# Second attention of a token tower on one core: six score banks, score products in groups of four, keys and values in 64-row tiles

## The edit

Scores rotate through six banks instead of five, from block 1 on. The four score products of a block are issued as one group; from block 2 on the group waits once, until two masks of the block before are done. The queries of chunk 1 go ahead of the first scores, and its keys and values (for the state and the value products) directly behind them, in front of the loop. Keys and values are computed per half of the sequence in 64-row tiles with 64 rows of the weights, each half into a bank of its own, where before both halves came from one 128-row product with a block-diagonal weight. The fillers left in the loop (keys of chunk 1, two state updates) stand behind `spend(j)`; both state terms stand ahead of the last `spend`. The state steps on VectorE start two masks earlier.

```diff
--- before.py
+++ after.py
@@ -41,7 +41,7 @@
...
 VW = 2 * QH * (ROWS + DH)
-SCORE_BANKS = (1, 2, 3, 0, 4)
+SCORE_BANKS = (0, 4, 5, 1, 2, 3)
 
@@ -433,6 +433,14 @@
...
 
+        def score_bank(u):
+
+            return bank((1, 2, 3, 0)[u] if u < 4 else SCORE_BANKS[(u - 2) % len(SCORE_BANKS)])
+
+        def kv_bank(b):
+
+            return (4, 5, 6, 4)[b]
+
         def ids_bank(c):
@@ -524,7 +532,8 @@
...
             for b in range(4):
-                pool.wait_ge(d_kv_ready, b + 1)
+                if b % 2 == 0:
+                    pool.wait_ge(d_kv_ready, b + 2)
                 nc.gpsimd.tensor_tensor(kd_tok[:, 4 * b:4 * b + 4, :], kv_tok[:, 4 * b:4 * b + 4, 0:D],
@@ -784,11 +793,15 @@
...
 
-            def keys_values(b):
-
-                for j in (2 * b, 2 * b + 1):
-                    last = mm(ps[:, 5 if b else 4, (j % 2) * 2 * P:(j % 2 + 1) * 2 * P], hn[:, j * P:(j + 1) * P], W("dec_kv"))
-                last.then_inc(d_kv_ps, 1)
+            def keys_values(c):
+
+                for j in range(4 * c, 4 * c + 4):
+                    for half in range(HALVES):
+                        rows = slice(half * D, (half + 1) * D)
+                        last = mm(ps[:, kv_bank(2 * c + half), (j % 4) * P:(j % 4 + 1) * P], hn[rows, j * P:(j + 1) * P],
+                                  W("dec_kv")[rows, half * P:(half + 1) * P])
+                        if j % 4 == 3:
+                            last.then_inc(d_kv_ps, 1)
 
@@ -797,7 +810,7 @@
...
                     for half in range(HALVES):
-                        last = mm(ps[half * D:(half + 1) * D, 5, (u % NB) * D:(u % NB + 1) * D], kd_tok[:, n, :], kv_tok[:, n, D:2 * D])
+                        last = mm(ps[half * D:(half + 1) * D, 7, (u % NB) * D:(u % NB + 1) * D], kd_tok[:, n, :], kv_tok[:, n, D:2 * D])
                 last.then_inc(d_upd_ps, 1)
@@ -806,15 +819,17 @@
...
                 if u == 4:
-                    pe.wait_ge(d_kv_ready, 1)
-                    pe.wait_ge(v_heads_ready, 1)
+                    pe.wait_ge(d_kv_ready, 2)
+                    pe.wait_ge(d_scored, 3)
                 if u == 4 * (NB // 2):
...
                     pe.wait_ge(d_k_ready, 1)
-                if u >= len(SCORE_BANKS):
-                    pe.wait_ge(d_scored, u - len(SCORE_BANKS) + 1)
+                if u == 8:
+                    pe.wait_ge(d_kv_ready, 4)
+                if u >= 8 and r == 0:
+                    pe.wait_ge(d_scored, u - 2)
                 rows = slice(r * ROWS, (r + 1) * ROWS)
-                mm(bank(SCORE_BANKS[u % len(SCORE_BANKS)]), dk[rows, j * P:(j + 1) * P],
+                mm(score_bank(u), dk[rows, j * P:(j + 1) * P],
                    q_heads[rows, j, :, :].rearrange("p h t -> p (h t)"), tile_position=(r * ROWS, 0)).then_inc(d_scores, 1)
@@ -824,8 +839,10 @@
...
                         pe.wait_ge(v_heads_ready, 2)
+                        pe.wait_ge(d_kv_ready, 3)
                     else:
                         pe.wait_ge(v_heads_late, 2)
+                        pe.wait_ge(d_upd_ready, 2)
                 pe.wait_ge(d_scored, 4 * j + 4)
@@ -854,39 +871,35 @@
...
             keys_values(0)
+            hidden(1)
+            queries(1)
+
+            def scores(j):
+                for r in range(4):
+                    score(4 * j + r)
+
+            scores(0)
+            pe.wait_ge(d_kv_ready, 1)
+            pe.wait_ge(d_decayed, 1)
             keys_values(1)
-            hidden(1)
-            for r in range(4):
-                score(r)
-            queries(1)
             for j in range(NB):
                 if j + 1 < NB:
-                    score(4 * j + 4)
-                if j == 0:
-                    pe.wait_ge(d_kv_ready, 2)
-                    pe.wait_ge(v_heads_ready, 2)
-                    mm(bank(5), W("dec_k"), chunk(hn, 1)).then_inc(d_qk_ps, 1)
-                elif j == 1:
+                    scores(j + 1)
+                if j == NB - 1:
+                    state_terms(0)
+                    state_terms(1)
+                spend(j)
+                if j == 1:
+                    pe.wait_ge(d_decayed, 2)
+                    mm(bank(7), W("dec_k"), chunk(hn, 1)).then_inc(d_qk_ps, 1)
+                elif j == 2:
+                    pe.wait_ge(d_kd_ready, 4)
                     pe.wait_ge(d_k_ready, 1)
-                    keys_values(2)
-                elif j == 2:
-                    pe.wait_ge(d_kv_ready, 3)
-                    keys_values(3)
+                    update_half(0)
                 elif j == 3:
-                    pe.wait_ge(d_kv_ready, 4)
-                    pe.wait_ge(d_kd_ready, 4)
-                    update_half(0)
-                elif j == 4:
                     pe.wait_ge(d_upd_ready, 1)
                     update_half(1)
-                elif j == NB - 1:
-                    state_terms(0)
-                if j + 1 < NB:
-                    for r in range(1, 4):
-                        score(4 * j + 4 + r)
-                spend(j)
             project(0)
-            state_terms(1)
             project(1)
@@ -1083,37 +1096,40 @@
...
 
-                act.wait_ge(d_qk_ps, 2 * c + 1)
+                act.wait_ge(d_qk_ps, (1, 3)[c])
                 for h in range(QH):
...
 
+            def tiles_of(t, b):
+
+                return t[:, 8 * (b // 2):8 * (b // 2) + 8, :].rearrange("p (j h) w -> p j h w", h=HALVES)[:, :, b % 2, :]
+
             def keys_values(b):
...
                     act.wait_ge(v_heads_ready, b + 1)
-                A_(kv_tok[:, 4 * b:4 * b + 4, :], bank(5 if b else 4).rearrange("p (n w) -> p n w", w=P), ACT.Copy).then_inc(d_kv_ready, 1)
+                A_(tiles_of(kv_tok, b), bank(kv_bank(b)).rearrange("p (n w) -> p n w", w=P), ACT.Copy).then_inc(d_kv_ready, 1)
 
...
                 act.wait_ge(d_kv_ready, b + 1)
-                A_(v_heads[:, 4 * b:4 * b + 4, :].rearrange("p n (h w) -> p n h w", h=HEADS)[:, :, :, 0:DH],
-                   kv_tok[:, 4 * b:4 * b + 4, D:2 * D].rearrange("p n (h d) -> p n h d", h=HEADS), ACT.Copy).then_inc(v_heads_late, 1)
+                A_(tiles_of(v_heads, b).rearrange("p j (h w) -> p j h w", h=HEADS)[:, :, :, 0:DH],
+                   tiles_of(kv_tok, b)[:, :, D:2 * D].rearrange("p j (h d) -> p j h d", h=HEADS), ACT.Copy).then_inc(v_heads_late, 1)
 
             heads(0)
-            keys_values(0)
-            keys_values(1)
+            for b in range(4):
+                keys_values(b)
             heads(1)
+            act.wait_ge(pool_zeroed, 3)
+            spread_values(2)
+            spread_values(3)
             act.wait_ge(d_qk_ps, 4)
-            A_(chunk(dk, 1), bank(5), ACT.Copy).then_inc(d_k_ready, 1)
-            act.wait_ge(pool_zeroed, 3)
-            for b in (2, 3):
-                keys_values(b)
-                spread_values(b)
+            A_(chunk(dk, 1), bank(7), ACT.Copy).then_inc(d_k_ready, 1)
             for k in range(2):
                 act.wait_ge(d_upd_ps, k + 1)
-                A_(updates[:, k * NB:(k + 1) * NB, :], bank(5).rearrange("p (n d) -> p n d", d=D), ACT.Copy).then_inc(d_upd_ready, 1)
+                A_(updates[:, k * NB:(k + 1) * NB, :], bank(7).rearrange("p (n d) -> p n d", d=D), ACT.Copy).then_inc(d_upd_ready, 1)
             for c in range(NCH):
@@ -1423,8 +1439,9 @@
...
                 dve.wait_ge(d_kv_ps, b + 1)
-                V.tensor_copy(v_heads[:, 4 * b:4 * b + 4, :].rearrange("p n (h w) -> p n h w", h=HEADS)[:, :, :, 0:DH],
-                              bank(4 + b).rearrange("p (n w) -> p n w", w=P)[:, :, D:2 * D].rearrange("p n (h d) -> p n h d", h=HEADS)) \
+                own = v_heads[:, 0:8, :].rearrange("p (j h) w -> p j h w", h=HALVES)[:, :, b, :]
+                V.tensor_copy(own.rearrange("p j (h w) -> p j h w", h=HEADS)[:, :, :, 0:DH],
+                              bank(kv_bank(b)).rearrange("p (j w) -> p j w", w=P)[:, :, D:2 * D].rearrange("p j (h d) -> p j h d", h=HEADS)) \
                     .then_inc(v_heads_ready, 1)
@@ -1433,17 +1450,17 @@
...
                     dve.wait_ge(d_spent, u // 4 - 1)
-                TT(scored[u % 8], bank(SCORE_BANKS[u % len(SCORE_BANKS)]), decay[:, 4 * g:4 * g + 4, :].rearrange("p h t -> p (h t)"),
+                TT(scored[u % 8], score_bank(u), decay[:, 4 * g:4 * g + 4, :].rearrange("p h t -> p (h t)"),
                    ALU.mult).then_inc(d_scored, 1)
...
                     order.did(V.memset(state[:, 0, :], 0.0))
-                for k in range(2 * u - 40, min(2 * u - 38, NT - 1)) if u >= 20 else []:
+                for k in range(2 * u - 36, min(2 * u - 34, NT - 1)) if u >= 18 else []:
                     if k % NB == 0:
...
                     order.did(STT(state[:, k + 1, :], state[:, k, :], block_decay[:, 0:1], updates[:, k, :], ALU.mult, ALU.add))
-                if u == 2 * NT - 5:
+                if u == 2 * NT - 6:
                     order.wait()
```

## The program it belongs to

```python
def _lightning_attn(q, k, v, slopes):       # 8 heads of 8, blocks of CHUNK = 128 tokens
    ...
    mask = jnp.where(diff >= 0, jnp.exp(-s * diff), 0.0)[None]
    ...
    def step(S, xs):
        qi, ki, vi = xs
        scores = jnp.einsum('bhcd,bhed->bhce', qi, ki) * mask
        intra = jnp.einsum('bhce,bhed->bhcd', scores, vi)
        inter = jnp.einsum('bhcd,bhde->bhce', qi * q_dec, S)
        S_new = blk * S + jnp.einsum('bhcd,bhce->bhde', ki * k_dec, vi)
        return (S_new, intra + inter)
    ...
...
qkv = (x @ w_qkv).reshape(b, l, 3, h, d)
...
out = o.transpose(0, 2, 1, 3).reshape(b, l, c) @ w_proj + b_proj
```

## Baseline

| | |
|---|---|
| median of 3 runs | 538.25 us (536.74 to 538.54) |
| profiled execution, its own time | 536.17 us |
| its span | 534.0 us |
| PE busy | 471.1 us (88%) |
| DVE busy | 337.4 us (63%) |
| ACT busy | 332.2 us (62%) |
| POOL busy | 150.7 us (28%) |
| second attention, from the first query product to the last projection | 430.80 to 473.19 us of the span |

### One profiled run, no edit

How to read it: one execution, slowest core, us unless ns; L and a number is a source line. 1 busy time by engine, 2 the same in 40 slices (tenths; PEclk the granted TensorE clock), 3 DMA queues, 4 the chain that set the end, 5 groups by cost and what they waited for, 6 DMA issues and landing times.

```text
span 534.0 us, 9647 instructions
## 1 busy us (share of the span) xinstructions
PE 471.1 (88%) x2864; PEld 291.4 (55%) x2864; DVE 337.4 (63%) x892; ACT 332.2 (62%) x888; POOL 150.7 (28%) x157
## 2 busy tenths in 40 slices
PE   2699989888789789787899999999999999988995
PEld 2443435542432533532789898898989745553221
DVE  2267643552642733624898999989999756834574
ACT  1034664347546455465999999999999771035453
POOL 5700303000000000000577676777777511000000
PEclk9999999979989889789999999999999999898899
DMA  6468100000000000000000000000000000000721
GB/s 248 111 184 263 45 2 0 1 17 1 15 17 15 0 17 15 0 0 1 1 0 0 0 0 0 0 0 0 0 0 0 0 1 2 2 0 1 185 56 41
DMA packets 13329, 16.59 MB, mean 31 GB/s; under 512 B 3120, under 2 KB 12144, under 8 KB 13056
## 3 DMA queue, kind: packets, MB, share of 16 engines
q1 hardware_dynamic: 12656, 15.00, 10.1%
q10 hardware_dynamic: 144, 1.22, 0.6%
q0 software_dynamic: 512, 0.13, 0.2%
HBM read 15.70 MB, written 0.66 MB: 31 GB/s over the span
## 4 chain that ended last, share of the span: by engine, by line
issue 45%; PE 22%; POOL 21%; DVE 4%; ACT 3%; DMA 2%; POOLq 1%; ACTq 0%
PE ps L535 22%; POOL f_rstd_sb L524 18%; POOL ids L506 3%; DMA ids<-id_table,idx 1%; ACT squares L977 1%; POOL wide L516 1%; DVE space L1158 1%; ACT logs L982 1%; DMA idx<-token_idx 1%; POOLq L523 1%; DVE x L1152 0%; DVE space L1152 0%; POOLq L521 0%; DVE act_h L1152 0%; DVE space L1155 0%
## 5 line engine op out<-in xcount | busy, mean ns | idle before, releaser
L524 POOL TENSOR_TENSOR f_rstd_sb<-f_sumsq,minus_half 128x4 f32<-128x4 f32 x120 | 120.8, 1007 | 210.3 <-DVE f_sumsq L1390 210.3
L535 PE MATMUL ps<-ct,space 128*128 128x128 f32 x480 | 89.6, 310 | 4.2 <-ACT space L1072 1.6
L1158 DVE SCALAR_TENSOR_TENSOR space<-ps,f_c_gain,space 128x128 f32<-128x128 f32 x240 | 73.2, 347 | 17.8 <-ACT space L1062 10.9
L535 PEld LDWEIGHTS ps<-ct,space 128*128 128x128 f32 x480 | 66.7, 188 | 16.9 <-ACT space L1072 10.3
L535 PE MATMUL ps<-f_w,space 128*128 128x128 f32 x480 | 73.2, 275 | 0.0
L1072 ACT ACTIVATE space<-space 128x128 f32<-128x128 f32 x240 | 68.2, 310 | 2.8 <-DVE space L1158 0.4
L535 PEld LDWEIGHTS ps<-f_w,space 128*128 128x128 f32 x480 | 63.1, 192 | 0.0
L1067 ACT ACTIVATE f_squares<-ps 128x128 f32<-128x128 f32 x240 | 61.5, 277 | 0.3 <-PE ps L535 0.3
L1062 ACT ACTIVATE space<-ps,f_c 128x256 f32<-128x256 f32 x120 | 55.3, 461 | 3.8 <-PE ps L535 1.2
L761 PE MATMUL ps<-ct,space 128*128 128x128 f32 x240 | 52.1, 299 | 1.2 <-DVE space L1152 1.2
L1152 DVE TENSOR_TENSOR space<-ps,f_rstd_sb 128x256 f32<-128x256 f32 x120 | 49.8, 415 | 0.8 <-POOL f_rstd_sb L524 0.8
(11 more groups left out here) (238 smaller groups left out, 706.7 us busy)
## 6 DMA issues: line engine op xcount, KB each, us to landing
space<-id_dram SPq DMA_DIRECT2D x5, 768.0 KB, 6.3
wide<-share_dram SPq DMA_DIRECT2D x12, 256.0 KB, 6.5
wide<-id_dram SPq DMA_DIRECT2D x3, 768.0 KB, 11.1
ct<-consts ACTq DMA_DIRECT2D x1, 1192.0 KB, 5.9
wt<-weights SPq DMA_DIRECT2D x1, 1150.0 KB, 8.6
la<-layer_a SPq DMA_DIRECT2D x4, 225.5 KB, 2.6
lb<-layer_b SPq DMA_DIRECT2D x4, 194.5 KB, 2.4
space<-id_dram SPq DMA_DIRECT2D x3, 256.0 KB, 4.3
```

Source lines behind the costliest of these rows:

```text
L524: nc.gpsimd.tensor_tensor(f_rstd_sb[:, g, :], f_sumsq[:, g, :], minus_half[:, :], ALU.pow).then_inc(f_rstd, 1)
L535: return nc.tensor.matmul(o, l, r, start=start, stop=stop, **kw)
L1158: return V.scalar_tensor_tensor(out=o, in0=a, scalar=s, in1=b, op0=op0, op1=op1)
```

## On the chip

The kernel now needs 1.2% less time.

The changed kernel takes 531.67 us (median of 4 runs, 528.64 to 534.13) against 537.5 for the kernel before beside it; the ratio is 0.9878 (95% interval 0.9839 to 0.9917). Timed again unaltered, it took 529.55 us against 537.7, ratio 0.9857 (0.9821 to 0.9894). So the change saves 5.8 to 8.2 us: 1.2 to 1.4%, small but clear of the intervals. A ratio is taken over the fast executions of both kernels, so it need not be the quotient of the two medians.

A forecast was written before the change was run, and what follows sets the result against it. Neither TensorE nor VectorE is saturated in the attention loop; they take turns. Masking ends 6.5 - 1.5 - 0.5 = 4.5 us earlier, plus 1.2 us behind the last mask: together 5.7 us, so 532.6 us, range 530.6 to 535.2.

The forecast's parts named there:

- the step that missed: Behind the last mask: second state product (1.09 us) leaves the space before the last projection, no queueing behind a copy; 1.2 us.
- the main cause: Attention loop: a lone score product, then three, costs each block a slot of about 1.05 us that grouping removes.
- seven such blocks: Attention loop: seven blocks each pay a slot of about 1.05 us for the score product issued alone.
- VectorE's waits: Attention loop: waits for TensorE fall from 6.5 us to about 1.5, left at block 1 and behind fillers.
- the first mask 0.5 us later: Loop start: queries of chunk 1 and half-price keys and values ahead of the first scores add 0.5 us.
- the cost of a lower clock: Last value products and projections: an earlier clock fall makes them run longer, taking back 0.5 to 1.5 us.

## Afterwards

### Why the prediction held, and the step that missed

The forecast was 532.6 us, 5.7 less than before, with a range of 530.6 to 535.2; measured were 531.67 and, timed again, 529.55 us, beside 537.5 and 537.7 for the kernel before. The second lies 1 us below the range. The forecast named the main cause and sized the loop well, but part of the hit is luck: a gain of 1.2 us behind the loop did not come, and 1.7 us that nobody had forecast came in the expert stage.

**The main cause is the grouping of the four score products of a block.** One product of 32 rows by 512 columns held TensorE 1.12 us, three held it 1.13 and four 1.14, so issuing one and then three paid a slot of 1.05 us per block while VectorE stood idle. (The prediction counted seven such blocks; the trace before has five, blocks 1 to 5, since no filler stood in the last two. Its sum used the measured waits, so this changes nothing in it.) From the first normalised tile to the last mask the kernel before took 38.2 us and the changed one 33.1. With everything else of the change kept and only the old order put back (one, a filler such as a state update, three, value products), the last mask came 3.5 us later again and the kernel took 533.75 us, ratio 0.9949 to the kernel before. With the grouping alone put into the kernel before, the last mask came 4.05 us earlier, most of the 5.1. But that kernel took 536.67 us, only 0.5 less than the kernel before beside it (ratio 0.9945, 0.9894 to 0.9995): in its trace the stretches behind the last mask were 1.6 us longer each. Up to the last mask the cause is shown from both sides; how much of it reaches the end depends on what follows. The Trainium skill states it in "TensorE: Matmul & The Clock Gate", section "Part 3: Packing small matmuls — row/col tiling": products in different row groups overlap, and a pack of them takes one product's time plus a few ns for each further one. The trace agrees: 1.12 us for one, 1.14 for four.

**VectorE's waits were sized right.** The prediction took 6.5 us of waits for TensorE down to 1.5; the trace has 1.63: 0.68 at block 1, 0.27 at block 3 and 0.68 at block 4, behind fillers, as it said. It placed the first mask 0.5 us later; it was 0.41. Those two account for 4.5 us. The gain of 5.1 has 0.6 more, and it lies in VectorE's own busy time: between the start of the first mask and the end of the last it is busy 25.60 us before and 25.04 after, with the same work. I attribute this, without a run that isolates it, to what a mask loses behind a wait: one mask alone takes 0.69 us, two in a row 1.28, and there are eight waits before against three after.

**The 64-row keys and values matter little.** They take 1.16 us per chunk instead of 1.95, but computed again by 128-row products they moved the last mask by 0.50 us only, and the kernel took 531.05 us. The first scores start 0.49 us earlier with the 64-row products and not 0.8, since the 128-row products ahead of them and behind them take 0.10 us more each; and the second chunk's set lies in a wait of TensorE. The Trainium skill's "TensorEngine Tiling (Array Packing)", section "Theoretical Speedup", gives a speedup of up to 2x where a dimension is at most 64. Here it was 1.95 / 1.16 = 1.7.

**The missed step: nothing was gained behind the last mask, where 1.2 us were forecast.** The prediction took the second state product out of the path, since it now stands ahead of the last value products, and left the cost of a lower clock, which it had put at 0.5 to 1.5 us, out of its sum. From the end of the last mask to the end of the second residual addition both kernels took 5.8 us. The granted clock of the changed kernel was 0.74 in 460 to 464 us, after TensorE had been busy 1.77 of the 4 us before and had waited 1.14 us for the masks ahead of the last score group and 1.68 ahead of the value products of block 6. These took 1.93 us and pushed both state terms (2.56 us) past the last mask. With 28 short products put into those waits it stayed at full clock (1.00), the value products took 1.08 us, and the stretch behind the last mask 4.36 us instead of 5.81. So the lower clock costs 1.45 us there. At full clock the stretch is 1.46 us shorter than before, where it ran at 1.00 too. So moving the state product was worth its 1.2, and the term that missed is the clock's. The Trainium skill's "TensorE: Matmul & The Clock Gate", section "What's actually happening", says that the throttled clock is the default and activity releases it. The two traces agree, 0.74 with the waits and 1.00 with them filled.

The clock was low before too (0.58 in 464 to 468 us, the value products of block 6 took 1.94 us), but there these products started 4.09 us ahead of the last mask's end, and the masks hid them. After the change they start only 2.33 us ahead of it. The multiplication of the state by the head-block mask (1.39 us on VectorE) now sits ahead of the last mask of block 6 and holds them back; no run moved it alone. Even at full clock the state terms end 0.65 us past the last mask.

**What the prediction did not have: the expert stage is 1.7 us shorter.** This is the mixture of experts, which begins with the router product. Its code is the same, yet from there to the end it took 54.0 us in both traces of the kernel before and 52.3 to 52.4 in both of the changed one. The clock dips to about 0.72 over 6 us in either, but at another place. After the change it dips in the first 6 us, where TensorE had 1.15 us of idle time before, and the idle time takes it up; before the change it dips in the next 6 us, in products with little slack (PE busy 5.97 of 6.00). The trace of the kernel with the grouping alone, whose clock is full in these 12 us, bears this out: the first expert's result is added 15.20 us after the router product there, 15.19 in the changed kernel and 16.84 in the kernel before. So the early dip costs nothing and the later one 1.65 us. The gain up to the router product, 5.0 us, plus this 1.7 give 6.7, between the measured 5.8 and 8.2. The kernel with TensorE kept busy shows the same trade from the other side: 1.45 us won behind the masks and 1.7 lost there, and a time no better than the changed kernel's, 530.01 us. What decides where this dip lands stays open. Two traces each of the kernel before and of the changed one agree, which speaks for the program; but two of ten executions of the kernel with the grouping alone were over 6 us faster than the other eight, more than the 3.9 us by which the code ahead of the attention varied, and neither of the two was traced.

### What to carry to other kernels

Products in separate row groups are worth their concurrency only if they are issued back to back: one that goes ahead to be early pays for all four. The bank count then sets the cover. A sixth bank lets a group start with two masks outstanding (1.28 us of masking over a 1.14 us group), and a wait was left only at block 1 and behind fillers. With five, one mask is outstanding, and four blocks waited 0.7 us each. And when the fillers leave a loop, its TensorE idles: read the granted clock behind the loop, and in the next stage too, before counting what stands at its end. What a lower clock costs depends on where it lies: nothing under the masks or in idle time, 1.45 us behind the last mask.

### What the runs showed of the hardware that I had not expected

- The expert stage, whose code no edit touched, took 52.3 to 52.4 us in four traces of three kernels, 54.0 to 54.1 in three traces of two others and 55.6 in the trace of one more, with the clock down at another place in each group. In the two kernels traced twice it repeated within 0.1 us. Short products put in 13 to 21 us ahead of the stage were enough to move it from the first group to the second.
- Code that no edit touched, ahead of the second attention, took 429.3 to 433.2 us in eight executions, a spread of 3.9 us beside a gain of 5.8 to 8.2. Only distances inside the stage, the same to 0.01 us up to the last mask in the repeats, show what an edit does.
